# Two transposed tiles of a graph-attention kernel made by VectorE and a round trip through DRAM instead of TensorE

### What is the reference?

```python
# layer 0, twice a GAT layer (W1: 512 -> 4 heads x 256, W2: 1024 -> 512)
xl = (x @ W).reshape(B, N, H, F)
e = leaky_relu(asrc[:, :, None, :] + adst[:, None, :, :], 0.2)
attn = softmax(where(mask, e, -1e9), axis=1)
out = einsum('bsdh,bshf->bdhf', attn, xl) + bias      # elu after the first
x = layernorm(x + out)
# layer 1
Wh = x @ W
e = leaky_relu(s_i[:, :, None] + s_j[:, None, :], 0.2)
attention = softmax(where(adj > 0, e, -9e15), axis=1)
x = layernorm(x + leaky_relu(einsum('bij,bjf->bif', attention, Wh)))
```

### Which lines change?

p1 and x1 are no longer transposed by TensorE. VectorE's transpose turns 32x32 blocks, here with a strided source. A store to a DRAM tensor and a load with 512-byte runs put the blocks in place, in `p1_t` and `x1_t`. ScalarE makes the high parts from there, and GpSimd the low ones (VectorE did that before). `z1` holds the turned blocks of p1 after its scores have been used. The tiles and stages are moved: second attention now trails by three steps and the third layer by four and five, `RING` and `x1` have one more buffer, the attention columns of layer one are stored by one DMA instead of four, the third output product writes `score` instead of `pair`, and the order of parts on every engine and of the DMAs is changed.

```diff
-    RING = 5
+    RING = 6
...
+            def blocks_out(g, r, made_s, in_s, blocks, dram, out_s):
+                c = r % 2
+                if live(g):
+                    wait(sp, made_s, g)
+                    wait_dma(sp, in_s, g - 2, c)
+                    sp.dma_start(dram[c].rearrange("b (i q) e -> (b i) (q e)", q=4), blocks).then_inc(out_s[c], 16)
+
+            def blocks_back(g, r, out_s, hi_s, lo_s, dram, turned, in_s):
+                c = r % 2
+                if live(g):
+                    wait_dma(sp, out_s, g, c)
+                    wait(sp, hi_s, g - 1)
+                    wait(sp, lo_s, g - 1)
+                    sp.dma_start(turned[:, :, :, :].rearrange("p b k j -> p b (k j)"),
+                                 dram[c].rearrange("b p e -> p b e")).then_inc(in_s[c], 16)
...
             def step(i, r):
-                columns2(i - 2, r - 2)
-                back2(i - 2, r - 2)
+                columns2(i - 3, r - 3)
+                x1_blocks_back(i - 4, r - 4)
+                back2(i - 3, r - 3)
+                p1_blocks_out(i - 1, r - 1)
+                load_x(i - 1, r - 1)
+                p1_blocks_back(i - 1, r - 1)
                 load_adj(i + 2, r + 2)
-                load_xt(i + 2, r + 2)
-                store_res(i - 5, r - 5)
                 columns1(i, r)
                 back1(i, r)
-                load_x(i, r)
+                load_xt(i + 2, r + 2)
+                columns3(i - 4, r - 4)
+                back3(i - 4, r - 4)
+                store_res(i - 5, r - 5)
...
+                x1_blocks_out(i - 3, r - 3)
...
             def step(i, r):
-                xw1(i, r, [0])
-                x1t(i - 3, r - 3)
-                xw1(i, r, [1, 2])
-                pt1(i - 1)
-                xw1(i, r, [3])
-                av3(i - 4)
+                xw1(i, r, [0, 1])
+                ht(i - 2, 0)
+                xw1(i, r, [2, 3])
+                ht(i - 2, 1)
+                hw2(i - 2, [0, 1])
+                av3(i - 5)
+                xw3_high(i - 4, [0, 1])
+                pt2(i - 3)
+                xw3_high(i - 4, [2, 3])
+                xw3_low(i - 4)
+                av2(i - 3)
                 av1(i - 1)
-                xw3(i - 3, [0, 1])
-                ht(i - 1, 0)
-                xw3(i - 3, [2, 3])
-                pt2(i - 2)
-                ht(i - 1, 1)
-                hw2(i - 1, [0, 1])
-                av2(i - 2)
-                hw2(i - 1, [2, 3, 4, 5, 6, 7])
+                hw2(i - 2, [2, 3, 4, 5, 6, 7])
...
-            def p1_halves(g):
-                if live(g):
-                    wait(act, pt1_s, g)
+            def p1_halves(g, r):
+                if live(g):
+                    wait_dma(act, p1t_in, g, r)
                     wait(act, av1_s, g - 1, 2)
-                    act.activation(p1_hi[:, :, :].rearrange("p a b -> p (a b)"), score[:, :],
-                                   ACT.Copy).then_inc(p1_hi_s, 1)
+                    act.activation(p1_hi[:, :, :].rearrange("p k (b j) -> p k b j", b=4),
+                                   p1_t[:, :, :, :].rearrange("p b k j -> p k b j"), ACT.Copy).then_inc(p1_hi_s, 1)
...
+            def turn_p1(g, r):
+
+                if live(g):
+                    wait(dve, p1_n_s, g)
+                    wait(dve, e1_s, g)
+                    dve.transpose(z1[:, :, :].rearrange("p h n -> p (h n)").rearrange("p (q k i) -> p q k i", q=4, k=H),
+                                  p1_n[:, :, :].rearrange("p k (i q) -> p q k i", q=4)).then_inc(p1b_s, 1)
...
+            def turn_x1(g, r):
+                if live(g):
+                    wait(dve, x1_s, g)
+                    wait_dma(dve, x1_out, g - 1, r - 1)
+                    dve.transpose(x1_blocks[:, :].rearrange("p (q k i) -> p q k i", q=4, k=KT3),
+                                  x1[:, r % 3, :].rearrange("p (k i q) -> p q k i", k=KT3, q=4)).then_inc(x1b_s, 1)
...
             def step(i, r):
                 normalise_p1(i - 1)
+                xl_rest(i - 1)
+                scores2(i - 3, r - 3)
+                x1_rest(i - 4)
...
+                residual_bias(i - 2, r - 2)
+                residual3(i - 5, r - 5)
+                p1_rest(i - 1)
+                scores1(i, r)
                 xt_rest(i + 1, r + 1)
...
                 make_masks(i + 1, r + 1)
-                scores3(i - 3, r - 3)
+                scores3(i - 4, r - 4)
```

More of the change, by code:

```diff
@@ L125, in resnorm_gat_kernel @@
             for n in ("col1_out", "col2_out", "col3_out", "rows1_in", "rows2_in", "rows3_in"))
+        p1_out, p1t_in, x1_out, x1t_in = (
+            [sem(f"{n}_{c}") for c in range(2)] for n in ("p1_out", "p1t_in", "x1_out", "x1t_in"))
         ident_zero, ident_made, consts_made = sem("ident_zero"), sem("ident_made"), sem("consts_made")
         pads_made, w_hi_made, w_lo_made, product_made = map(sem, ("pads_made", "w_hi_made", "w_lo_made", "product_made"))
-        wa_hi_made, wa_lo_made = sem("wa_hi_made"), sem("wa_lo_made")
+        wa_hi_made, wa_lo_made, att1_made = sem("wa_hi_made"), sem("wa_lo_made"), sem("att1_made")
         (xt_hi_s, xt_lo_s, x_b2_s, mask0_s, mask1_s) = map(
             sem, ("xt_hi_s", "xt_lo_s", "x_b2_s", "mask0_s", "mask1_s"))
-        (xw1_s, pt1_s, av1_s, ht_s) = map(sem, ("xw1_s", "pt1_s", "av1_s", "ht_s"))
-        (hw2_s, pt2_s, av2_s, x1t_s) = map(sem, ("hw2_s", "pt2_s", "av2_s", "x1t_s"))
+        (xw1_s, p1b_s, av1_s, ht_s) = map(sem, ("xw1_s", "p1b_s", "av1_s", "ht_s"))
+        (hw2_s, pt2_s, av2_s, x1b_s) = map(sem, ("hw2_s", "pt2_s", "av2_s", "x1b_s"))
         (xw3_s, av3_s) = map(sem, ("xw3_s", "av3_s"))
@@ L251, in columns1 @@
                     wait_dma(sp, rows1_in, g - 2, c)
-                    for h in range(H):
-                        sp.dma_start(att1_d[c, h].rearrange("(b j) -> b j", b=4),
-                                     att1t[24 + h::32, :]).then_inc(col1_out[c], 16)
+                    sp.dma_start(att1_d[c].rearrange("b h j -> (b h) j"), att1t[0::8, :]).then_inc(col1_out[c], 16)
             def back1(g, r):
@@ L258, in back1, with p1_blocks_out, p1_blocks_back, x1_blocks_out @@
                 if live(g):
-                    wait_dma(sp, col1_out, g, c, H)
+                    wait_dma(sp, col1_out, g, c)
                     wait(sp, z1_s, g - 1)
-                    sp.dma_start(rows1[:, :, :].rearrange("p h n -> p (h n)"),
-                                 rows(att1_d[c].rearrange("h n -> (h n)"), H * N)).then_inc(rows1_in[c], 16)
+                    sp.dma_start(rows1[:, :, :, :].rearrange("p b h j -> p (b h j)"),
+                                 rows(att1_d[c].rearrange("b h j -> (b h j)"), H * N)).then_inc(rows1_in[c], 16)
+            def blocks_out(g, r, made_s, in_s, blocks, dram, out_s):
[12 more added lines that the diff above has]
+                                 dram[c].rearrange("b p e -> p b e")).then_inc(in_s[c], 16)
+            def p1_blocks_out(g, r):
+                blocks_out(g, r, p1b_s, p1t_in, z1[:, :, :].rearrange("p h n -> p (h n)"), p1_d, p1_out)
+            def p1_blocks_back(g, r):
+                blocks_back(g, r, p1_out, p1_hi_s, p1_lo_s, p1_d, p1_t, p1t_in)
+            def x1_blocks_out(g, r):
+                blocks_out(g, r, x1b_s, x1t_in, x1_blocks[:, :], x1_d, x1_out)
+            def x1_blocks_back(g, r):
+                blocks_back(g, r, x1_out, x1_hi_s, x1_lo_s, x1_d, x1_t, x1t_in)
             def columns2(g, r):
@@ L360, in xw1 @@
                     wait(pe, xl_s, g - 1)
-                    wait(pe, wh_lo_s, g - 4)
-                    wait(pe, p2_lo_s, g - 3)
+                    wait(pe, wh_lo_s, g - 5)
+                    wait(pe, p2_lo_s, g - 4)
                 if is_step(g, 0):
@@ L377, in xw1 @@
                     mm.then_inc(xw1_s, 1)
-            def pt1(g):
-                if live(g):
[L382 to L386, removed]
             def pt2(g):
@@ L398, in av1 @@
                 if live(g):
+                    wait(pe, ht_hi_s, g - 1, 2)
+                    wait(pe, ht_lo_s, g - 1, 2)
                     wait(pe, p1_hi_s, g)
@@ L401, in av1 @@
                     wait(pe, xl_lo_s, g)
[L402 to L414, removed]
+                    for k in range(H):
+                        for n, v in enumerate((xl_hi, xl_lo)):
+                            pe.matmul(heads[:, k // 2, (k % 2) * F:(k % 2 + 1) * F], p1_hi[:, k, :],
+                                      v[:, k * F:(k + 1) * F], start=(k % 2 == 0 and n == 0), stop=False,
+                                      skip_group_check=True)
+                    wait(pe, p1_lo_s, g)
+                    for k in range(H):
+                        mm = pe.matmul(heads[:, k // 2, (k % 2) * F:(k % 2 + 1) * F], p1_lo[:, k, :],
+                                       xl_hi[:, k * F:(k + 1) * F], start=False, stop=(k % 2 == 1),
+                                       skip_group_check=True)
+                        if k % 2 == 1:
+                            mm.then_inc(av1_s, 1)
```

(131 more changed lines are left out.)

59 lines of the change are left out of this document (22 added, 37 removed).

### Where does the old version spend its time?

How to read it: one execution, slowest core, us unless ns; L and a number is a source line. 1 busy time by engine, 2 the same in 40 slices (tenths; PEclk the granted TensorE clock), 3 DMA queues, 4 the chain that set the end, 5 groups by cost and what they waited for, 6 DMA issues and landing times.

```text
span 2535.2 us, 58516 instructions
## 1 busy us (share of the span) xinstructions
PE 2467.5 (97%) x18304; PEld 2422.2 (96%) x18304; DVE 1799.8 (71%) x4737; ACT 1839.8 (73%) x4750; POOL 1331.4 (53%) x1289
## 2 busy tenths in 40 slices
PE   4999999999999999999999999999999999999995
PEld 4999999999999999999999999999999999999994
DVE  7677777777777777777777777777777777777773
ACT  3677777777777777777777777777777777777773
POOL 3555555555555555555555555555555555555541
PEclk8999999999999999999999999999999999999996
DMA  4122222122222122222222222222222212212210
GB/s 166 54 65 69 62 70 69 62 71 69 61 71 69 62 71 69 61 71 69 62 71 65 65 69 64 68 66 65 70 62 69 70 62 70 70 61 71 69 51 26
DMA packets 138691, 171.71 MB, mean 68 GB/s; under 512 B 20752, under 2 KB 69904, under 8 KB 138384
## 3 DMA queue, kind: packets, MB, share of 16 engines
q1 hardware_dynamic: 138384, 167.97, 21.3%
HBM read 133.96 MB, written 33.95 MB: 66 GB/s over the span
## 4 chain that ended last, share of the span: by engine, by line
PE 95%; DVE 1%; issue 1%; DMA 1%; POOL 1%; ACT 0%; SPq 0%; POOLq 0%; DVEq 0%; ACTq 0%
PE wide L339 43%; PE pair L339 29%; PE heads L405 5%; PE heads L421 4%; PE pair L448 4%; PE score L448 3%; PE heads L411 2%; PE score L385 2%; PE score L467 2%; PE wide L394 1%; DMA rows<-att_d 0%; DVE y L741 0%; DMA w_raw<-in_w 0%; DMA att_d<-att1t 0%; DVE w_lo L724 0%
## 5 line engine op out<-in xcount | busy, mean ns | idle before, releaser
L339 PE MATMUL pair<-w_hi,ht_hi 128*128 128x258 f32 x2048 | 425.6, 289 | 1.8 <-DVE ht_lo L795 1.8
L339 PE MATMUL pair<-w_lo,ht_hi 128*128 128x258 f32 x2048 | 413.8, 283 | 0.0
L339 PE MATMUL pair<-w_hi,ht_lo 128*128 128x258 f32 x2048 | 413.0, 283 | 0.0
L1015 POOL TENSOR_TENSOR xl_lo<-xl,xl_hi 128x1024 fp32r<-128x1024 f32 x128 | 307.2, 2400 | 162.8 <-ACT xl_hi L548 162.8
L339 PE MATMUL wide<-w_hi,xt_hi 128*128 128x344 f32 x1536 | 350.8, 336 | 20.6 <-DVE w_lo L724 11.6
L339 PEld LDWEIGHTS pair<-w_hi,ht_hi 128*128 128x128 f32 x2048 | 326.4, 190 | 13.9 <-issue 2.2
L339 PE MATMUL wide<-w_lo,xt_hi 128*128 128x344 f32 x1536 | 330.0, 323 | 0.0
L339 PE MATMUL wide<-w_hi,xt_lo 128*128 128x344 f32 x1536 | 328.6, 322 | 0.0
L339 PEld LDWEIGHTS pair<-w_lo,ht_hi 128*128 128x128 f32 x2048 | 319.3, 190 | 0.0
L339 PEld LDWEIGHTS pair<-w_hi,ht_lo 128*128 128x128 f32 x2048 | 317.6, 190 | 0.0
L1000 POOL TENSOR_TENSOR y<-lr,x 128x512 f32<-128x512 f32 x128 | 164.7, 1287 | 254.6 <-ACT lr L653 254.6
(11 more groups left out here) (113 smaller groups left out, 6335.0 us busy)
## 6 DMA issues: line engine op xcount, KB each, us to landing
xt<-in_x_t SPq DMA_DIRECT2D x128, 256.0 KB, 3.2
rows<-att_d SPq DMA_DIRECT2D x128, 256.0 KB, 3.4
x_in<-in_x SPq DMA_DIRECT2D x128, 256.0 KB, 3.7
out<-res SPq DMA_DIRECT2D x128, 256.0 KB, 2.7
rows<-att_d SPq DMA_DIRECT2D x256, 64.0 KB, 3.1
adj<-in_adj_t SPq DMA_DIRECT2D x128, 64.0 KB, 3.1
att_d<-att1t SPq DMA_DIRECT2D x512, 0.5 KB
w_raw<-in_w SPq DMA_DIRECT2D x9, 512.0 KB, 3.8
```

What stands on the lines that cost most here:

```text
L339: mm = pe.matmul(d, lhs[a], rhs[b](ch), start=(k == 0 and n == 0), stop=(k == kts - 1 and n == 2), skip_group_check=True)
L1015: pool.tensor_tensor(xl_lo[:, :], xl[:, 0:HF], xl_hi[:, :], ALU.subtract).then_inc(xl_lo_s, 1)
```

### How long did it take before?

| quantity | value |
|---|---|
| profiled execution, its span | 2536.96 us, 2535.2 us |
| busy: PE, DVE, ACT, POOL over the span | 97%, 71%, 73%, 53% |
| one step in the middle (first xw1 product to the next) | 1209.49 to 1228.57, 19.08 us |
| busy in 1200 to 1241 us, of 41.00: PE, DVE, ACT, POOL | 41.00, 29.46 (72%), 30.47 (74%), 22.53 (55%) |
| PE busy in 2450 to 2490, and in 2490 to 2536 | 36.45 of 40, 16.40 of 46 |
| PE transposes of x1 (L467) and p1 (L385), x512 each | 77.5 us each, mean 274 ns each |
| DVE low parts of p1 (L778) and x1 (L855) | mean 692 ns, 681 ns |
| DVE rden (L772, four heads), nmax (L766, four heads) | mean 178 ns, 669 ns |
| POOL p1 times rden (L954), xt_lo (L975, 128x512) | mean 1042 ns, 1297 ns |
| ACT leaky of a head (L556), p1_hi (L573) | mean 391 ns, 598 ns |
| ACT reading out a head's sum after its exponential (L566) | mean 187 ns |
| DMA queues | 21.3% of 16 engines' span, 66 GB/s |

### What did the forecast say?

The prediction took TensorE to bound the kernel, never idle in a steady step of 19.08 us. From 2537 us it took 114 us for the transposes and added 20 us for the ends, giving 2,443 us, range 2,418 to 2,510 us.

### Faster or slower?

New time over old: 0.9833, so faster.

The kernel after takes 2494.63 us (median of 4 runs, 2491.69 to 2497.63), the kernel before in the same runs 2537.34 us. The ratio is 0.9833 with a 95% interval of 0.9819 to 0.9848. That is 42.7 us less, where 94 us less was forecast.

The account below looks back on a forecast made before the run.

Parts of the forecast that it names:

- The transposes' price: On TensorE: each group of four transposes of p1 or x1 costs about 0.45 us, 114 us over the run.
- The ends: At the run's start and end: two exposed round trips and one more pipeline stage add 20 us.
- The step that failed: From one graph's scores to p1_lo, before the next scores: 15.7 us without handovers; 3.8 us more would make the step 19.5 us.
- the 2.5 us of slack: Room between the 15.7 us chain through p1 and the 18.2 us step; most expected to be used, with some stalls.
- The turn: VectorE's transpose of p1, estimated at 0.69 us from other 128x512 operations, replacing a subtraction of the same length.
- The rival that the traffic is the cause: Doubled DMA traffic slows all transfers alike; moving the load of x would give 2,475 to 2,495 us; no chance given.
- The rival that TensorE's own new order is the cause: TensorE's moved transposes make it wait and set the step; moving x's load would leave 2,490 to 2,500 us; no chance given.

### Why the gain was less than half of the forecast

**Main cause.** The change did take 0.9 us of TensorE work out of each step: undisturbed steps went from 19.08 to 18.19 us. But the mean step became 18.68 us, and 62 us in 127 steps were lost to a loop through the new store and load of p1, from one graph's first-layer scores to the next graph's. It closes in about 18.5 us, because ScalarE and SyncE, which go through their work in a fixed order, hold other graphs' work back behind their waits for p1. When p2's high part was put ahead of p1's on ScalarE, and the first layer's attention columns were stored before SyncE waits for p1's store, the step fell to 18.26 us and the time from 2494.6 to 2447.7 us, with p1's two transfers no shorter than they were (3.7 and 3.0 us, before 3.7 and 2.8), the same bytes moved and TensorE's order untouched.

**The transposes' price: right.** Forecast were 0.45 us for each group of four, a step of 18.2 us and 114 us in all. The undisturbed step fell from 19.08 to 18.19 us; against the mean step of 19.12 before, that is 127 x 0.93 = 118 us.

**The ends: right in size.** 20 us were put down for a deeper pipeline and two round trips; the time outside the steps grew from 106.7 to 122.9 us, by 16.2. The 118 us less these 16 and the 62 of the loop make up the 40 us between the two traced spans.

**The step that failed: the loop was summed along p1's own data only.** The forecast said that scores, leaky, maximum, exponentials, division, turn, store, load, p1_hi and p1_lo "follow one another" in 15.7 us without handovers, and that most of the 2.5 us of slack would be used with some stalls; the sum that gave 2,443 us had nothing in it for stalls, and they took 62 us. That chain's total was near: by the medians of the trace after it needs about 16 us, and in no step in the middle of the run did the scores wait for p1_lo. In part that is luck, as its terms were off both ways: the store took 3.7 us for 2.7, the load 2.8 for 3.4, the turn 1.1 for 0.7, and from the leaky to the end of the division it was 4.0 for 4.8. But it was the wrong chain. The two that close last go through neighbours in program order. On ScalarE, p1's high part waits for the load, and p2's high part, the second product, residual, statistics and the root stand behind it and in front of the next leaky: 18.5 us by the medians. On SyncE, the wait for p1's store and the issues of two loads stand before the store of the attention columns, which left 1.6 us after they were ready in the median step, and whose rows the scores then wait for. That this store took 3.58 us to let the rows go in the long steps and 2.15 us in the others made SyncE's branch the longer one there: by the medians it adds up to 19.1 us in the long steps and to 17.8 us in the others. Either one holds the step: with ScalarE's order alone changed the time was 2485.0 us, 10 less; with SyncE's alone 2509.9 us, 15 more; with both 47 less. Why SyncE's alone costs time and not nothing is in part read from its trace: p1's load became 0.2 us longer, and ScalarE's branch, which was left and now closes every step, pays for that. That the transfers which now run near the load made it longer was not tested.

By the Trainium skill, page "Perfetto Trace Analysis", section "Tensor Engine Instruction (MATMUL, LD_WEIGHTS)", the execution queues of ScalarE, VectorE and GpSimd are strictly first in, first out. The trace agrees: in one step ScalarE stood idle for 1.45 us before p1's high part, while p2's transpose, for which the next part was to be made, had been done for a microsecond.

**The turn: mis-sized.** VectorE's transpose of p1 was put at 0.69 us from other VectorE operations of 128x512 and takes 1.13 us. With the stride taken out of its source, which leaves the columns in another order than the product needs, it took 0.71 us, and the time fell by 26 us, because the operation lies on the loop.

**The rival that the traffic is the cause: a part.** Traffic went from 66 to 121 GB/s. With the load of x moved away from p1's store this took 3.1 us instead of 3.7, and the time was 2465.9 us, 29 less; 55 to 70 less had been expected from a store as short as x1's, 2.0 us. The neighbour makes the round trip longer, and the order turns the length into time. The traffic as such does not: with both orders changed it was the same.

**The rival that TensorE's own new order is the cause: no.** Four more transposes in each step, 0.40 us of work by the steps that TensorE sets, made the mean step 0.08 us longer and the kernel 18 us slower, where 127 x 0.40 = 51 us would be their price if TensorE set every step. And the edits that gave 47 us back left its order alone.

What is left open: the 0.07 us by which the step of 18.26 us with both orders changed is over the undisturbed one; and what makes the store of the columns slow in waves of steps, which are the kernel's long ones (mostly 18.9 to 19.5 us).

### What carries over to other kernels?

When a product on the engine that is the limit is replaced by a round trip through memory, look for loops, not only for busy shares: follow every engine's and every DMA queue's program order from the landing of the transfer back to the work that produces the next one, since an engine that waits in order makes all that stands behind the wait part of the loop. A loop with two branches of nearly equal length shows little, or a loss, when one is cut (10 us less, 15 us more) and most of its price when both are (47 us). The cheap remedy here was to put the wait later in the order, behind work that is ready; it needed no shorter transfer.

### What did the runs show of the hardware?

A VectorE transpose of 128x512 float32 took 712 ns from a plain source and 1130 ns when it read every fourth element. The Trainium skill, page "SBUF — State Buffer", section "Door 1: The DMA port swizzle", says that SBUF has lines of 16 bytes and that each access which goes to a new line pays for it. With every fourth float32 each element lies in another line, and the 418 ns more agree in direction; the Trainium skill gives no figure for them there.

A store of 256 KB from SBUF to DRAM took 2.0 us where only a store of 0.5 KB was issued close to it (x1's), and 3.7 us for p1, with a load of 256 KB issued 0.4 us behind it. With that load moved p1's store took 3.1 us. Loads of 256 and of 64 KB, issued 1.0 and 0.6 us ahead of it, were still there; whether they are the rest was not tested.

TensorE's matmul busy share hid the loss: 97% before, 96% after. The weight loads' share went from 96 to 92%. The Trainium skill, page "Perfetto Trace Analysis", section "Identifying the Most-Contended Engine", says to go by the weight loads rather than by matmul busy time; here that agrees. With both orders changed it was 94%, at the same 96% of matmul busy time.
